# Query-state products on sixteen 32x32 tiles, state products in the up banks, TensorE's program written out

**Profile.** How to read it: one execution, slowest core, us unless ns; L and a number is a source line. 1 busy time by engine, 2 the same in 40 slices (tenths; PEclk the granted TensorE clock), 3 DMA queues, 4 the chain that set the end, 5 groups by cost and what they waited for, 6 DMA issues and landing times.

```text
span 1057.7 us, 27901 instructions
## 1 busy us (share of the span) xinstructions
PE 982.5 (93%) x11014; PEld 558.0 (53%) x11014; DVE 823.9 (78%) x1440; ACT 687.5 (65%) x670; POOL 624.0 (59%) x903
## 2 busy tenths in 40 slices
PE   2457999999999999999999999999999999999995
PEld 2334555555555555555555555555555555555531
DVE  4888878787887778787888878887887878787752
ACT  4785666765676667666666666676667656766562
POOL 4766556665765566566665756676566656756200
PEclk9758999999999999999999999999999999999997
DMA  9922434443444444344434443444344434442332
GB/s 362 380 64 54 93 99 92 101 106 86 98 96 100 103 89 99 94 107 89 101 91 92 110 93 95 91 105 103 90 92 98 109 93 91 102 101 55 62 75 59
DMA packets 201310, 111.59 MB, mean 105 GB/s; under 512 B 171344, under 2 KB 171344, under 8 KB 200144
## 3 DMA queue, kind: packets, MB, share of 16 engines
q1 hardware_dynamic: 201168, 109.61, 41.4%
HBM read 50.86 MB, written 16.78 MB: 64 GB/s over the span
## 4 chain that ended last, share of the span: by engine, by line
PE 83%; DVE 8%; issue 5%; ACT 3%; DMA 1%; SPq 0%; DVEq 0%; ACTq 0%
PE gu_ps L878 21%; PE at_ps L892 19%; PE gu_ps L869 18%; PE at_ps L828 6%; PE at_ps L853 6%; PE at_ps L859 4%; PE at_ps L815 3%; PE at_ps L804 2%; PE at_ps L808 2%; DVE sm L569 2%; PE at_ps L841 1%; DMA ffn<-in_w_gate_t 1%; DVE wgu L685 1%; ACT ffn L469 1%; ACT ffn L449 1%
## 5 line engine op out<-in xcount | busy, mean ns | idle before, releaser
L449 ACT ACTIVATE ffn<-ffn,hqs 128x2048 f32<-128x2048 f32 x64 | 128.3, 2004 | 206.9 <-DVE hqs L644 206.9
L869 PE MATMUL gu_ps<-wgu,xqT 128*128 128x512 bf16 x1024 | 244.1, 382 | 10.7 <-ACT ffn L444 6.2
L878 PE MATMUL gu_ps<-wgu,xqT 128*128 128x512 bf16 x1024 | 244.7, 382 | 0.0
L892 PE MATMUL at_ps<-stage_up 128*128 128x512 bf16 x1024 | 233.9, 382 | 8.3 <-DMA stage_up<-ffn 8.3
L346 POOL TENSOR_TENSOR ve<-mv,eps 128x1 f32<-128x1 f32 x64 | 15.4, 241 | 323.3 <-DVE mv L596 323.3
L618 DVE TENSOR_TENSOR ffn<-gu_ps,ffn 128x1024 f32<-128x1024 f32 x128 | 156.1, 1219 | 60.3 <-PE gu_ps L878 49.8
L569 DVE TENSOR_TENSOR sm<-at_ps,causal_sb 128x1024 f32<-128x1024 f32 x128 | 150.9, 1217 | 65.9 <-PE at_ps L828 62.9
L444 ACT ACTIVATE ffn<-gu_ps,sgu 128x1024 f32<-128x1024 f32 x128 | 142.0, 1109 | 58.1 <-PE gu_ps L869 54.8
L869 PEld LDWEIGHTS gu_ps<-wgu,xqT 128*128 128x128 bf16 x1024 | 99.8, 98 | 121.8 <-ACT ffn L444 19.5
L892 PEld LDWEIGHTS at_ps<-stage_up 128*128 128x128 bf16 x1024 | 100.7, 98 | 117.7 <-DMA stage_up<-ffn 9.4
L624 DVE TENSOR_REDUCE pmax<-ffn 128x1 f32<-128x1024 f32 x128 | 154.9, 1210 | 2.3
(11 more groups left out here) (78 smaller groups left out, 1287.3 us busy)
## 6 DMA issues: line engine op xcount, KB each, us to landing
x_sb<-in_x SPq DMA_DIRECT2D x64, 256.0 KB, 2.6
c_sb<-in_ctx SPq DMA_DIRECT2D x64, 256.0 KB, 2.6
out<-ffn SPq DMA_DIRECT2D x64, 256.0 KB, 2.5
tab<-in_tables SPq DMA_DIRECT2D x8, 512.0 KB, 11.6
ffn<-in_w_gate_t SPq DMA_DIRECT2D x4, 1024.0 KB, 11.9
stage_up<-in_w_up_t SPq DMA_DIRECT2D x4, 1024.0 KB, 17.7
ffn<-in_w_down_t SPq DMA_DIRECT2D x4, 1024.0 KB, 7.0
xqT<-xq SPq DMA_TRANSPOSE x64, 2.4
```

Of the source, the lines that this page charges most:

```text
L449: a.activation(pr[:, t.k % 2, :], pr[:, t.k % 2, :], ACT.Copy, scale=hqs[:, t.k % 2:t.k % 2 + 1], bias=MAGIC).then_inc(h_rounded, 1)
L869: last = mm(gu_ps[:, 0, 512 * c:512 * (c + 1)], xqT[:, t.k % 4, k, :], wg[:, k, 1024 * half + 512 * c:1024 * half + 512 * (c + 1)], start= ...
L878: last = mm(gu_ps[:, 1, 512 * c:512 * (c + 1)], xqT[:, t.k % 4, k, :], wu[:, k, 1024 * half + 512 * c:1024 * half + 512 * (c + 1)], start= ...
L892: last = mm(dn_ps, hqT[:, t.k % 2, k, :], wd[:, k, :], start=(k == 0), stop=(k == KB - 1))
```

**Old kernel.**

| what | value |
|---|---|
| the profiled execution's own time | 1059.56 us |
| its span in the profile | 1057.7 us |
| TensorE busy | 982.5 us (93%) |
| VectorE / ScalarE / GpSimd busy | 823.9 (78%) / 687.5 (65%) / 624.0 us (59%) |
| TensorE, 500 to 600 us, granted clock 1.00 | 100.00 us busy of 100 |
| chain of waits that ended last, share by engine | TensorE 83%, VectorE 8%, issue 5%, ScalarE 3% |
| TensorE idle before masked scores times values (L853), until VectorE's mask (L569) | 4.5 us over the run |
| TensorE idle before the state products (L841), until VectorE's mask (L569) | 9.4 us over the run |

**Task.**

```python
x = x + retention(layernorm(x), ctx, ctx)
    # q, k = xpos(split(Q)), xpos(split(K)), v = split(V)
    # scores = einsum('bhsd,bhtd->bhst', q, k) * D      D: causal decay mask
    # out = einsum('bhst,bhtd->bhsd', scores, v)
x = x + bitffn(layernorm(x), w_gate, w_up, w_down)
    # gate = silu(bitlinear(x, w_gate)); up = bitlinear(x, w_up)
    # return bitlinear(gate * up, w_down)
```

**Modification.** Queries times state: the product of head (g, j) now writes its own PSUM quadrant j ^ g (exclusive or) of bank g, so that the sixteen products of a tile use all sixteen 32x32 tiles of TensorE, where before they used the four on the diagonal. Masked scores times values writes the same quadrants. The transpose of the attention puts the blocks back in order by its output pattern, and the copy to SBUF reads four banks. The state products move from before `attend` to the end of the step before, after the transposes of queries and keys; they write into the banks of `up`, and are now made for all 64 tiles, chunk 3 too; VectorE's update of the state moves to the front of its step and is also made for chunk 3. `up` half 0 has a new wait, on the state's update. TensorE's loop is written out as one straight program; the other engines keep theirs.

```diff
-        oT_ps, on_ps, st_ps, dn_ps = at_ps[:, 0, :], at_ps[:, 1, :], at_ps[:, 2, 0:P], at_ps[:, 0, :]
+        oT_ps, on_ps, dn_ps = at_ps[:, :, 0:P], at_ps[:, 1, :], at_ps[:, 0, :]
+        st_ps = gu_ps[:, 1, 0:P]
...
                 wait(pool, c_loaded[slot], n.uses(4, 16) + 16)
-                wait(pool, attn_done, n.times(1, -1))
+                wait(pool, state_product, n.times(1, -1))
...
-                a.activation(oT[:, :], oT_ps, ACT.Copy).then_inc(attn_copied, 1)
+                a.activation(oT[:, :, :], oT_ps, ACT.Copy).then_inc(attn_copied, 1)
...
                 wait(dve, attn_done, n.times(1, 0))
-                wait(dve, scores_done, n.times(4, 4))
+                wait(dve, scores_done, n.times(1, 1))
                 v.tensor_tensor(sm[:, 2 * pair:2 * pair + 2, :], at_ps[:, 2 * pair:2 * pair + 2, :],
                                 causal_sb[:, :, :], ALU.mult).then_inc(masked, 1)
             def update_state(n):
                 c = n.chunk()
-                if c == CH - 1:
-                    return
-                wait(dve, state_product, n.states(c + 1))
+                wait(dve, state_product, n.times(1, 1))
+                wait(dve, attn_done, n.times(1, 0))
                 if c == 0:
                     v.tensor_copy(st[:, 0, :], st_ps).then_inc(state_updated, 1)
...
-                v.tensor_scalar(sgu[:, n.k % 4, :], wdq[:, GATE:UP + 1], astep[:, n.k % 8:n.k % 8 + 1], None,
+                v.tensor_tensor(sgu[:, n.k % 4, :], wdq[:, GATE:UP + 1], astep[:, n.k % 8:n.k % 8 + 1].to_broadcast([P, 2]),
                                 ALU.mult).then_inc(gu_scales, 1)
...
                 n = s + LAG
+                if n.exists():
+                    update_state(n)
...
             def transpose_qk(n):
                 wait(pe, q_rotated, n.times(1, 1))
-                wait(pe, state_updated, (n - 1).states(min((n - 1).chunk(), 2) + 1))
...
-            def transpose_attn(n):
-                wait(pe, attn_copied, n.times(1, 1))
+            def state(n):
+                slot = n.k % 4
+                wait(pe, c_loaded[slot], n.uses(4, 16) + 16)
+                wait(pe, k_rotated, n.times(1, 1))
+                if (n - LAG - 1).exists():
+                    wait(pe, prod_done, n.times(2, -2 * LAG))
                 for g in range(GR):
-                    last = nc.tensor.transpose(on_ps[:, P * g:P * (g + 1)], oT[:, P * g:P * (g + 1)], ident[:, :])
-                last.then_inc(attn_natural, 1)
+                    for j in range(HPG):
+                        head = slice(P * g + HD * j, P * g + HD * (j + 1))
+                        last = mm(st_ps[HD * j:HD * (j + 1), HD * g:HD * (g + 1)], kr[:, n.k % 2, head],
+                                  c_sb[:, slot, head], start=True, stop=True)
+                last.then_inc(state_product, 1)
             def scores(n):
                 wait(pe, qkT_copied, n.times(1, 1))
-                wait(pe, attn_copied, n.times(1, 0))
                 wait(pe, x2_done, n.times(1, 0))
-                if (n - LAG - 2).exists():
+                if (n - LAG - 1).exists():
                     wait(pe, y_done, n.times(1, -LAG - 1))
                 for g in range(GR):
                     for j in range(HPG):
                         cols, r = slice(P * g, P * (g + 1)), slice(HD * j, HD * (j + 1))
-                        done = mm(at_ps[:, j, cols], kT[r, cols], qT[r, cols], start=True, stop=True)
-                        if g == GR - 1:
-                            done.then_inc(scores_done, 1)
...
-            def state(n):
-                slot, c = n.k % 4, n.chunk()
-                wait(pe, c_loaded[slot], n.uses(4, 16) + 16)
-                wait(pe, masked, n.times(2, 1))
-                if c < CH - 1:
-                    for g in range(GR):
-                        for j in range(HPG):
-                            head = slice(P * g + HD * j, P * g + HD * (j + 1))
-                            last = mm(st_ps[HD * j:HD * (j + 1), HD * g:HD * (g + 1)], kr[:, n.k % 2, head],
-                                      c_sb[:, slot, head], start=True, stop=True)
-                    last.then_inc(state_product, 1)
+                        last = mm(at_ps[:, j, cols], kT[r, cols], qT[r, cols], start=True, stop=True)
+                last.then_inc(scores_done, 1)
+            def attn_block(g, j):
+                c = j ^ g
+                return at_ps[HD * c:HD * (c + 1), g, 0:P]
             def attend(n):
                 slot, c = n.k % 4, n.chunk()
-                if c > 0:
-                    wait(pe, state_updated, n.states(c))
+                wait(pe, state_updated, n.times(1, 1))
                 wait(pe, masked, n.times(2, 2))
                 for g in range(GR):
                     for j in range(HPG):
-                        r, cols = slice(HD * j, HD * (j + 1)), slice(P * g, P * (g + 1))
-                        last = mm(oT_ps[r, cols], c_sb[:, slot, P * g + HD * j:P * g + HD * (j + 1)],
-                                  sm[:, j, cols], start=(g == 0), stop=(c == 0), skip_group_check=True)
+                        last = mm(attn_block(g, j), c_sb[:, slot, P * g + HD * j:P * g + HD * (j + 1)],
+                                  sm[:, j, P * g:P * (g + 1)], start=True, stop=(c == 0), skip_group_check=True)
                 if c > 0:
                     for g in range(GR):
                         for j in range(HPG):
-                            r, cols = slice(HD * j, HD * (j + 1)), slice(P * g, P * (g + 1))
-                            last = mm(oT_ps[r, cols], st[r, (c - 1) % 2, HD * g:HD * (g + 1)], qT[r, cols],
-                                      start=False, stop=True, skip_group_check=True)
+                            r = slice(HD * j, HD * (j + 1))
+                            last = mm(attn_block(g, j), st[r, (c - 1) % 2, HD * g:HD * (g + 1)],
+                                      qT[r, P * g:P * (g + 1)], start=False, stop=True, skip_group_check=True)
                 last.then_inc(attn_done, 1)
+            def transpose_attn(n):
+                wait(pe, attn_copied, n.times(1, 1))
+                for g in range(GR):
+                    block = on_ps[:, P * g:P * (g + 1)].rearrange("p (a b e) -> p a b e", a=2, b=2)
+                    if g & 2:
+                        block = block[:, ::-1]
+                    if g & 1:
+                        block = block[:, :, ::-1]
+                    last = nc.tensor.transpose(block, oT[:, g, :], ident[:, :])
+                last.then_inc(attn_natural, 1)
             def gate(t, half):
                 if half == 0:
...
             def up(t, half):
                 wait(pe, prod_done, t.times(2, half))
+                if half == 0 and (t + LAG).exists():
+                    wait(pe, state_updated, (t + LAG).times(1, 1))
                 for c in range(2):
                     for k in range(GR):
                         last = mm(gu_ps[:, 1, 512 * c:512 * (c + 1)], xqT[:, t.k % 4, k, :],
...
                     scores(n)
                     if m == GATE:
                         total_weight(m)
-                    state(n)
                     attend(n)
                     if m != GATE:
                         total_weight(m)
                     transpose_attn(n)
                 transpose_qk(n + 1)
+                state(n + 1)
             def step(s):
                 if early(s):
...
                     up(s, 0)
                     gate(s, 1)
                 if n.exists():
-                    state(n)
                     attend(n)
                 if s.exists():
                     up(s, 1)
...
                     down(s - 1)
                 if (n + 1).exists():
                     transpose_qk(n + 1)
+                    state(n + 1)
             pe.wait_ge(consts_set, 6)
-            steps(pe, step)
+            for s in range(-LAG - 1, NT + 1):
+                step(Tile(None, s))
```

More of the change, by code:

```diff
@@ L136, in retention_bitffn_kernel @@
         st = sb("st", [P, 2, P])
-        oT = sb("oT", [P, H])
+        oT = sb("oT", [P, GR, P])
         x2 = sb("x2", [P, 8, H])
@@ L725, in early_step @@
                     narrow_weight(m, WPARTS - 1)
-                if n.exists():
-                    update_state(n)
                 ln1_stats(n + 2)
```

**Outcome.** The kernel now needs 0.99% more time.

The changed kernel takes 1069.25 us (median of 11 runs, 1063.39 to 1075.77) against 1059.94 us before (11 runs, 1058.72 to 1061.84): ratio 1.0099, 95% interval 1.0079 to 1.0120. It is 9 us slower, and its runs scatter four times as widely. The profiled execution took 1069.21 us, its span is 1067.4 us.

The account below looks back on a forecast made before the run. TensorE, working without a pause in the steady part, was taken as the bound, so a step lasts as long as its matmuls' sum. 29 - 4 - 6 - 3 + 3 = 19 us less gave 1041 us; predicted 1043 us, range 1029 to 1068.

Parts of the forecast that it names:

- the sum: Whole kernel: 29 - 4 - 6 - 3 + 3 = 19 us less, giving 1041 us.
- a way to the other side: Queries times state: matmuls sharing a row group or output quadrant do not overlap, stay at 1.01 us; about 1071 us.
- the one on the loop's round: Loop jumps: written-out TensorE saves 0.92 us at seven rounds, but VectorE stands 3.47 us and TensorE waits; 2 us counted.
- Queries times state: 48 of 64 tiles: spread over sixteen 32x32 tiles, 1.01 us falls to 0.40 to 0.45 us, saving 29 us.
- State products for chunk 3 and the move: Added TensorE work: last chunks' products 16 times 0.27 us, 4 us; draining between full-size matmuls 0.1 us in 64 tiles, 6 us.
- Exchanged order in masked scores: Masked scores times values: one round's last column group comes first in the next, perhaps 0.05 us of 1.01, 3 us in all.
- The start: Start of the kernel: the change may give 1 or 2 us.
- TensorE written out: TensorE's loop jumps: removes its own 0.92 us at each of seven rounds, but only 2 us counted for VectorE's mask.
- The other engines follow a shorter step: Steady steps: VectorE, ScalarE and the transposing DMA seem to follow a step 0.4 us shorter.

**Why the prediction was wrong.**

The forecast was 1043 us, 1029 to 1068. The main cause of the measured outcome is where the change left VectorE's loop among its instructions: it now starts at number 189 instead of 183, and six jumps back cost 20.4 us more than before. By the traces these instructions are fetched in blocks of 128, with a border, inferred from the stands, at number 192: from 183 or 189 the loop touches four blocks and each jump fetches them anew, from 195 or 196 it touches three and no jump fetches anything. Eight idle instructions ahead of the loop, which move it to 196, took the changed kernel from 1069.25 to 1036.46 us; seven ahead of the old kernel's loop, which move it to 189, took that one from 1058.67 to 1072.53 us. With the loop on three blocks in both, the changed kernel is the quicker, 1036.46 against 1056.07 us; with the loop at 189 in both, 1069.25 against 1072.53 us, a difference that is not clear of the scatter. The first pair, from two sets of runs in which the kernel before took 1058.42 and 1058.67 us, makes the change worth 19.6 us. That this is near the 19 us of the sum is luck in good part: the saving was put 3 us too high and the state products some 8 us too low, and the start, the exchanged order and TensorE's pauses made up for it. But its place costs the changed kernel 32.8 us (1069.25 less 1036.46), where the old one paid 2.6 us for its own (1058.67 less 1056.07, runs made together).

The forecast also named a way to the other side: queries times state stay at 1.01 us and the kernel takes about 1071 us. The measured 1069.25 us lies near it by accident, for they took 0.47 us.

- **The step that failed** is the one on the loop's round, where each engine jumps back: "VectorE stands still for 3.47 us there", and "TensorE then waits for that mask, so that I count only 2 us for it". The stand was read, and taken for a constant that the change could not touch. But the change adds instructions to VectorE's program, ahead of the loop and at its head, and the stand depends on them: it became 3.33 and 2.60 us with one instruction in between, and a step of the jump went from 17.1 to 19.5 us and more. With VectorE's program written out every one of these steps took 14.96 us and the kernel 1036.76.
- **The slow clock** is a second part of the same loss. After the gap of 3 us TensorE ran at half its clock for a while, the lower level of 1.2 GHz: eight matmuls in 3.25 us instead of 1.74, and a granted clock of 0.97 and 0.95 in the 50 us around two of the jumps. Three of the six long steps are 1.2 to 2.8 us longer than 19.5 us for it. It seems to come and go from run to run: the four quickest of the 11 runs had a mean clock of 0.987 to 0.989, the four slowest 0.963 to 0.982. That is a hint only, since this mean also holds the slow stretches at a run's start and end, and the old kernel, too, scattered by 8.6 us in 13 later runs. With the gaps gone the granted clock stayed at 1.00 at all six jumps of the profiled execution, and four runs lay within 1.5 us (1035.44 to 1036.91).
- **Queries times state: 1.01 to 0.40-0.45 us, 29 us in all.** It took 0.47, so 26 us. With the diagonal tiles put back alone it was 1.01 again and the kernel 24 us slower, 1093.12 us. So matmuls that share rows of the array or a quadrant of the output do run beside each other here, at least in part: with more than four tiles at work some always share both. The Trainium skill ("TensorEngine Tiling (Array Packing)", Tiling Modes) states that the 32x32 mode has sixteen tiles and that different tiles can load weights and multiply in parallel; the trace agrees in kind, but four times as many tiles made it 2.1 times as fast, not 4 times.
- **State products for chunk 3 and the move, 4 and 6 us.** Too low: alone between full-size matmuls a set costs 0.49 us where it cost 0.27, so 16 times 0.49 and 48 times 0.22 us, about 18 us, are the terms that 10 us stood for. The same page of the Trainium skill (Tiling Modes, Key Properties) states that a change of the tiling mode drains the engine; this placement has two such changes more, and the 0.22 us agree with it; that a drain is what they are was not shown.
- **Exchanged order in masked scores, 3 us.** Nothing: 1.01 us before and after.
- **The start, 1 to 2 us.** It gave 4.6. The transposes of queries and keys had waited for the state's update 7.0 us in the first steps, a wait that is gone; `up`'s new one takes 3.1 to 3.5 us there.
- **TensorE written out, 2 us.** The forecast took 0.92 us from one jump for all and counted seven; the trace has six, of 0.55 to 1.05 us. In the kernel as changed it was worth 5 us by the medians (with TensorE's loop back 1074.66 us, in runs that scatter by as much), but not for the reason given: with its loop back TensorE stood still for 3.8 to 4.4 us at each jump, 24.6 us in all, and did not wait for the masks there. So the longer stand hides the other, and putting the loop back lost little only because VectorE's stands cost nearly as much at the same place. In the old kernel with VectorE's loop on three blocks TensorE's six pauses were 4.9 us. What the loop of TensorE would cost the changed kernel once VectorE's stands are gone was not run.
- **The other engines follow a shorter step.** Right: with the stands gone every step of the steady part is 14.96 or 14.49 us, and TensorE is busy there without a pause.

The rest of the profile's account closes: 4.6 us less at the start, 6.4 less in ordinary steps, 20.4 more at the jumps, 0.3 more at the end, 9.7 us in the span.

**What to carry to other kernels.**

A stand with the releaser "issue" right after a loop's jump is not a fixed price. Here it depended on where the loop lay: on how many blocks of instructions it touched and how near to a block's end it started, and any change that adds or takes instructions of that engine moves it. So before a small change is judged on a kernel with loops, look at the step of the jump in both traces, for every engine that has a loop, and compare both versions at the same place: a few idle instructions ahead of the loop, or that engine's program written out, do it in one run. Where a critical engine waits for another that has just jumped, both cost and effect on the clock count.

**What the runs showed of the hardware.**

- **Instructions in blocks of 128.** In three programs VectorE's second stand fell exactly ahead of its instruction number 192 (or the one after it), at three different places of the work, with the loop's first instruction at 183, 189 and again 189. The next instruction started 2.6 to 2.9 us after the loop's first (with TensorE's loop back in the changed kernel 2.7 to 4.4). What lies ahead of number 0 is not seen, so the border is inferred from the stands.
- **Three blocks stay, four do not.** A loop of 275 or 278 instructions on four blocks was fetched anew at each jump (42 to 44 small packets in the run, five to a round), on three blocks it was not (13 packets). No loop that starts in the middle of a block was run. The Trainium skill ("Runtime: NRT & Kernel Launch", Instruction fetch mechanics) states that an engine's instruction memory is refilled in blocks while it executes, and that a branch to a block outside it stalls until that block is fetched. The runs agree, with stands of 2.9 to 3.6 us before the first instruction behind the jump. The block of 256 instructions (16 KiB) that it gives does not fit VectorE's queue, whose packets have 8192 bytes; those of the other instruction queue have 16384.
- **Sixteen tiles.** Matmuls on sixteen 32x32 tiles passed at 0.47 us for 16 float32 products of 128 columns, against 1.01 us on four tiles. The four products that write one bank at a time come from four row groups and write four different quadrants.
- **The clock after a gap.** TensorE's granted clock was halved, for a stretch during or behind the gap, at six jumps of six where TensorE's longest gap was 3.8 to 4.4 us (the changed kernel with TensorE's loop back), at three of six where two gaps of 1.3 to 1.5 and 2.9 to 3.1 us followed each other (the changed kernel), and at two of six where the longest was 1.3 to 1.8 us (the old kernel with its loop moved to 189). It stayed at 1.00 at all six jumps of the kernel before, whose longest gap there is 1.05 us, and with its loop on three blocks, with 0.96 us.
